# Turning x on TensorE instead of loading it twice, and making kernel groups 2 and 3 in chunks 0 to 3

### What is the reference?

```python
u_m = u * mask[:, None, :]
kernel = _get_kernel(log_dt, C, log_A_real, A_imag, Lq)
y = irfft(rfft(u_m, 2 * Lq) * rfft(kernel, 2 * Lq))[..., :Lq]
y = (y + u_m * D[:, None]) * mask[:, None, :]
x = x + y
x = x + einsum("bnr,bor->bno", einsum("bni,bri->bnr", x, B1[id1]), A1[id1])
x = x + einsum("bnr,bor->bno", einsum("bni,bri->bnr", x, B2[id2]), A2[id2])
x = x + transpose(einsum("bct,bcd->bdt", x, w[id3])) + biases[id3]
```

### What does the change do?

The load of x in plain order goes, with its buffer `xt`. After the convolution of a chunk TensorE multiplies both float16 parts of the reversed x by a reversing matrix into PSUM bank 6, and the merge under the mask, the rounding and the split work on that bank. The bank is single: the turn of chunk n waits for the split of chunk n - 1. Reversed x gets five slots in place of three, all loaded ahead. The tables of group 2 are made before chunk 0 and its products follow chunk 0; group 3's angles are in chunk 1, its tables in chunk 2 and its products in chunk 3. The loads of Toeplitz pairs wait for the stored block that a channel lies in, no longer for a whole group. The adapters' product `ps_g` moves from bank 6 to a part of bank 7.

```diff
-XS = 3
-XBS = 3
+XBS = 5
-K_AT, K_TABLES, K_TURNS = (None, None, 3, 8), (None, None, 1, 6), (None, None, None, 4)
+K_AT, K_TABLES, K_TURNS = (None, None, 0, 3), (None, None, None, 2), (None, None, None, 1)
...
-        ps_g = ps[:, 6, 0:4 * R]
+        ps_g = ps[:, K_BANK, 256:256 + 4 * R]
+        x_turns = ps[:, 6, :].rearrange("p (s i t) -> p s i t", s=2, i=2)
+        x_in_time = ps[:, 6, :].rearrange("p (h t) -> p t h", h=BANK_CH)
...
-                for n in range(XS):
-                    to, of = x_group(n)
-                    sp.dma_start(m.xt[:, to, :, :], x[:, of, :, :]).then_inc(first_x_loaded[n], 16)
...
                     for h in channels(q):
-                        if h < GROUPS[1][0] and h % GROUPS[0][1] == 0:
-                            sp.wait_ge(first_k_stored[h // GROUPS[0][1]], 16)
-                    for g in range(1, len(GROUPS)):
-                        if q == first_pair(g):
-                            sp.wait_ge(k_stored, 16 * E * g)
+                        g, e = block_of(h)
+                        sp.wait_ge(k_stored[e], 16 * (g + 1))
                     load_toeplitz(q)
...
-                load_x_back(3)
-                load_x_back(4)
+                load_x_back(5)
...
-                load_x_back(5)
                 for n in range(CHUNKS - 1):
-                    if n % 2 and n // 2 + XS < XCHUNKS:
-                        load_x(n // 2 + XS)
-                    if n % 2 == 0 and n and n // 2 + 2 + XBS < XCHUNKS:
-                        load_x_back(n // 2 + 2 + XBS)
+                    if n in (2, 4):
+                        load_x_back(XBS + n // 2)
...
                     if n >= XHS:
                         act.wait_ge(conv_done, BANK_CH * (n - XHS + 1))
+                        act.wait_ge(x_turned, 2 * (n - XHS + 1))
...
-                    S.activation(by_time(m.x1h, n), x_chunk(n), ACT.Copy).then_inc(x1h_ready, 1)
+                    S.activation(by_time(m.x1h, n), x_in_time, ACT.Copy).then_inc(x1h_ready, 1)
...
                 store_k(act, 1, range(E))
+                trig(2)
+                decay(2)
                 for n in range(CHUNKS):
                     low_y(n)
                     if n == 0:
-                        trig(2)
                         high_x(2)
...
-                    V.copy_predicated(x_chunk(n), m.mask[:].rearrange("p j b h -> p (j b) h"), m.y[:, n % 2, :, :]).then_inc(x1_ready, 1)
+                    dve.wait_ge(x_turned, n + 1)
+                    dve.wait_ge(y_ready, n + 1)
+                    V.copy_predicated(x_in_time, m.mask[:].rearrange("p j b h -> p (j b) h"), m.y[:, n % 2, :, :]).then_inc(x1_ready, 1)
...
                 make_mask(range(J))
+                tables(2)
                 for n in range(CHUNKS):
                     keep(n)
...
+                def turn_x(n):
+                    if n == 0:
+                        pe.wait_ge(reverse_ready, 1)
+                    else:
+                        pe.wait_ge(x1l_ready, n)
+                    slot, first = n // 2 % XHS, n % 2 * 2
+                    for side in range(2):
+                        for part in range(2):
+                            for a in range(2):
+                                last = PE.matmul(x_turns[HALF * a:HALF * (a + 1), side], m.reverse[:, side, :],
+                                                 m.xhl[:, slot, part, first:first + 2, JB * a:JB * (a + 1)],
+                                                 start=(part == 0), stop=(part == 1), skip_group_check=True)
+                    last.then_inc(x_turned, 1)
...
                 for n in range(CHUNKS):
                     convolve(2 * n)
                     convolve(2 * n + 1)
+                    turn_x(n)
```

More of the change, by code:

```diff
@@ L57 @@
 _WIDTHS = (("step_c", TC), ("step_a", TC), ("phase", 1), ("half_pi", 1), ("sign", 1), ("t_of", J), ("row_t", 1), ("row_w", 1),
-           ("lag0", TC), ("eye2", H), ("q_scale", P), ("mix", 4 * R), ("ident", P), ("ident_b", P), ("ident_a", P))
+           ("lag0", TC), ("eye2", H), ("q_scale", P), ("mix", 4 * R), ("reverse", P), ("ident", P), ("ident_b", P), ("ident_a", P))
 COL, _at = {}, 0
@@ L73, in channels, with block_of @@
     return low, low + 2
-def first_pair(g):
-    return min(q for q in range(H // 2) if max(channels(q)) >= GROUPS[g][0])
+def block_of(h):
+    g = max(g for g in range(len(GROUPS)) if GROUPS[g][0] <= h)
+    return g, (h - GROUPS[g][0]) // GROUPS[g][1]
 def shape_constants():
@@ L98, in shape_constants @@
     c[:, COL["q_scale"]] = own * np.where(layer == 0, 1 / A_SCALE**2, 1 / A_SCALE)[:, None]
+    c[p, COL["reverse"].start + HALF * (p // HALF) + HALF - 1 - p % HALF] = 1.0
     c[p, COL["ident"].start + p] = 1.0
@@ L130, in storage @@
     m.ident = sb("ident", [P, P], F16)
+    m.reverse = sb("reverse", [P, 2, HALF], F16)
     m.mask = sb("mask", [P, J, B, BANK_CH], U8)
@@ L145, in storage @@
     m.x_back = sb("x_back", [P, XBS, BANK_CH, 2 * JB], F32)
-    m.xt = sb("xt", [P, XS * XC // BANK_CH, JB, BANK_CH], F32)
     m.xhl = sb("xhl", [P, XHS, 2, BANK_CH, 2 * JB], F16)
@@ L190, in over_steps, with program @@
     return const(m, name).unsqueeze(1).broadcast_to([P, E * GROUPS[g][1], TC])
-def program(nc, x, x_back, par, d_skip, consts, ids, b_tab, a_tab, w_tab, out):
+def program(nc, x_back, par, d_skip, consts, ids, b_tab, a_tab, w_tab, out):
     V, S, PE, GP = nc.vector, nc.scalar, nc.tensor, nc.gpsimd
@@ L204, in program @@
             sem(n) for n in ("consts_loaded", "par_loaded", "d_loaded", "ids_loaded", "mix_loaded"))
-        first_x_loaded, x_loaded = ([sem(f"{n}{s}") for s in range(XS)] for n in ("first_x_loaded", "x_loaded"))
         first_x_back_loaded, x_back_loaded = ([sem(f"{n}{s}") for s in range(XBS)] for n in ("first_x_back_loaded", "x_back_loaded"))
         toep_loaded = [sem(f"toep_loaded{s}") for s in range(TS)]
-        zeros_ready, pad_stored, k_stored = sem("zeros_ready"), sem("pad_stored"), sem("k_stored")
-        first_k_stored = [sem(f"first_k_stored{e}") for e in range(E)]
+        zeros_ready, pad_stored = sem("zeros_ready"), sem("pad_stored")
+        k_stored = [sem(f"k_stored{e}") for e in range(E)]
         dve_step, angles_made = sem("dve_step"), sem("angles_made")
@@ L213, in program @@
         rates_ready, par_ready = sem("rates_ready"), sem("par_ready")
-        d_ready, ident_ready = sem("d_ready"), sem("ident_ready")
+        d_ready, ident_ready, reverse_ready = sem("d_ready"), sem("ident_ready"), sem("reverse_ready")
         decay_args, turns_u, turns_v = sem("decay_args"), sem("turns_u"), sem("turns_v")
@@ L218, in program @@
         xh_ready, xl_ready = sem("xh_ready"), sem("xl_ready")
+        x_turned = sem("x_turned")
         conv_done, y_low, y_ready, x1_ready, x1h_ready, x1l_ready = (sem(n) for n in ("conv_done", "y_low", "y_ready", "x1_ready", "x1h_ready", "x1l_ready"))
@@ L282, in store_k @@
                 src = m.khl[TC * e:TC * (e + 1), 0:q, :, :].rearrange("a q c s -> a q (c s)")
-                eng.dma_start(dst, src).then_inc(k_stored if g else first_k_stored[e], 16)
+                eng.dma_start(dst, src).then_inc(k_stored[e], 16)
         with nc.Block() as block:
@@ L345, in load_x_back @@
                     gp.dma_start(m.x_back[:, n % XBS, :, :], x_back[:, n * BANK_CH:(n + 1) * BANK_CH, :]).then_inc(x_back_loaded[n % XBS], 16)
[L347 to L350, removed]
                 GP.memset(m.zeros[:], 0.0).then_inc(zeros_ready, 1)
@@ L409, in high_k @@
                     act.wait_ge(k_done, g + 1)
-                    if g == 1:
+                    if g:
                         for e in range(E):
-                            act.wait_ge(first_k_stored[e], 16)
-                    elif g:
-                        act.wait_ge(k_stored, 16 * E * (g - 1))
+                            act.wait_ge(k_stored[e], 16 * g)
                     S.activation(m.khl[:, 0:GROUPS[g][1], :, 0], k_bank(g), ACT.Copy).then_inc(k_high, 1)
@@ L460, in _ @@
                 act.wait_ge(rest_loaded, 16)
+                S.activation(m.reverse[:].rearrange("p s r -> p (s r)"), const(m, "reverse"), ACT.Copy).then_inc(reverse_ready, 1)
                 S.activation(m.ident[:], const(m, "ident"), ACT.Copy).then_inc(ident_ready, 1)
@@ L476, in _ @@
                     high_x1(n)
-                    if n == 0:
-                        decay(2)
                     for k in range(QUADS):
@@ L675, in keep @@
                     V.tensor_tensor(m.y[:, n % 2, :, :], conv_part(n, 0), m.y[:, n % 2, :, :], ALU.add).then_inc(y_ready, 1)
[L676 to L680, removed]
+                    dve.wait_ge(x_turned, n + 1)
                     dve.wait_ge(y_ready, n + 1)
-                    V.copy_predicated(x_chunk(n), m.mask[:].rearrange("p j b h -> p (j b) h"), m.y[:, n % 2, :, :]).then_inc(x1_ready, 1)
+                    V.copy_predicated(x_in_time, m.mask[:].rearrange("p j b h -> p (j b) h"), m.y[:, n % 2, :, :]).then_inc(x1_ready, 1)
                 def low_x1(n):
```

(8 more changed lines are left out.)

### Where does the old version spend its time?

One profiled execution on the slowest core, in us unless ns is written; L12 is line 12 of the kernel. 1 busy time (PEld: TensorE's weight loads), 2 busy tenths in 40 slices (PEclk: granted clock), 3 DMA queues, 4 the chain that ended last, 5 costly groups with the idle time before them and its releaser, 6 DMA issues.

```text
span 216.4 us, 6412 instructions; the slowest of 8 cores (206.4 to 216.4 us)
## 1 busy us (share of the span) xinstructions
PE 127.7 (59%) x2832; PEld 110.0 (51%) x2832; DVE 144.7 (67%) x281; ACT 84.9 (39%) x119; POOL 26.6 (12%) x34
## 2 busy tenths in 40 slices
PE   0000101953645619936979866585865929999982
PEld 0000001852644619926968765575765928575640
DVE  4899997985942124996597991697452765677561
ACT  2153180086211417257831232822342433445441
POOL 0476302100000000002400500310000000000000
PEclk9999999998879955995696999796797996999999
DMA  5999949939999946999991351899990000224324
GB/s 106 250 304 307 228 136 189 247 89 194 245 238 211 242 107 130 211 260 252 247 277 61 112 182 18 208 233 245 229 215 11 3 3 3 97 100 171 124 97 194
DMA packets 15037, 36.66 MB, mean 169 GB/s; under 512 B 6370, under 2 KB 6562, under 8 KB 15010
## 3 DMA queue, kind: packets, MB, share of 16 engines
q1 hardware_dynamic: 10018, 26.31, 49.1%
q0 software_dynamic: 2848, 9.71, 15.8%
q10 hardware_dynamic: 2144, 0.25, 0.9%
HBM read 31.76 MB, written 4.49 MB: 168 GB/s over the span
## 4 chain that ended last, share of the span: by engine, by line
PE 31%; DVE 31%; DMA 16%; issue 13%; ACT 5%; ACTq 1%; SPq 0%; DVEq 0%
DMA toep<-k_rows 10%; PE ps L827 10%; DMA k_rows<-khl 5%; PE ps L889 4%; PE ps L838 3%; PE ps L846 3%; PE ps L944 2%; DVE xt L682 2%; DVE y L675 2%; PE ps L938 2%; PE ps L952 2%; DVE bt L691 2%; PE ps L901 2%; DVE xhl L668 2%; DVE work L547 1%
## 5 line engine op out<-in xcount | busy, mean ns | idle before, releaser
L827 PE MATMUL ps<-xhl,toep 64*128 64x32 f16 (+11 forms) x2048 | 66.2, 225 | 34.5 <-issue 20.3
L827 PEld LDWEIGHTS ps<-xhl,toep 64*128 64x128 f16 x2048 | 61.6, 104 | 39.1 <-issue 34.5
L675 DVE TENSOR_TENSOR y<-ps,y 128x512 f32<-128x512 f32 x16 | 11.0, 690 | 25.5 <-ACT y L447 25.4
L451 ACT ACTIVATE x<-xt 128x512 f16<-128x512 f32 x16 | 10.1, 632 | 35.7 <-DVE xt L682 35.7
L447 ACT ACTIVATE y<-ps 128x512 f32<-128x512 f32 x16 | 9.4, 590 | 35.4 <-PE ps L827 35.3
L798 PE MATMUL ps<-k_v,k_u 128*32 128x32 f32 x128 | 2.4, 216 | 35.1 <-DVE k_v L630 32.7
L798 PEld LDWEIGHTS ps<-k_v,k_u 128*32 128x32 f32 x128 | 1.8, 126 | 35.3 <-issue 25.4
L702 DVE SCALAR_TENSOR_TENSOR a_hl<-work,a_hl 64x1024 f16<-64x1024 f32 x8 | 11.9, 1482 | 7.2 <-ACT a_hl L440 6.7
L686 DVE TENSOR_TENSOR x<-xt,x 128x512 f16<-128x512 f32 x16 | 11.0, 687 | 4.9 <-ACT x L451 4.9
L682 DVE COPY_PREDICATED xt<-mask,y 128x512 f32<-128x512 uint8 x16 | 11.8, 736 | 1.6
L838 PE MATMUL ps<-const,b_s 128*128 128x128 f32 x64 | 12.4, 373 | 0.0
(11 more groups left out here) (120 smaller groups left out, 229.6 us busy)
## 6 DMA issues: line engine op xcount, KB each, us to landing
toep<-k_rows SPq DMA_DIRECT2D x64, 272.0 KB, 11.6
out<-toep SPq DMA_DIRECT2D x8, 512.0 KB, 2.7
x_back<-in_x_back POOLq DMA_DIRECT2D x5, 512.0 KB, 10.9
xt<-in_x POOLq DMA_DIRECT2D x5, 512.0 KB, 12.0
x_back<-in_x_back SPq DMA_DIRECT2D x3, 512.0 KB, 7.9
xt<-in_x SPq DMA_DIRECT2D x3, 512.0 KB, 15.2
mix<-in_consts SPq DMA_DIRECT2D x1, 512.0 KB
const<-in_consts SPq DMA_DIRECT2D x1, 320.0 KB, 7.1
```

The costliest lines, as they stand in the source:

```text
L451: S.activation(by_time(m.x1h, n), x_chunk(n), ACT.Copy).then_inc(x1h_ready, 1)
L675: V.tensor_tensor(m.y[:, n % 2, :, :], conv_part(n, 0), m.y[:, n % 2, :, :], ALU.add).then_inc(y_ready, 1)
L827: last = PE.matmul(to, m.toep[rows, q % TS, cols, part], xs, start=(d == 0 and part == 0), stop=(d == LAGS - 1 and part == 0))
```

### How fast was the old version?

| | before |
|---|---|
| median of 3 runs | 217.09 us |
| the profiled execution's own time | 218.44 us |
| its span on the slowest core | 216.4 us |
| spans of the eight cores | 206.4 to 216.4 us |
| TensorE busy | 127.7 us (59%) |
| VectorE busy | 144.7 us (67%) |
| ScalarE busy | 84.9 us (39%) |
| moved by DMA | 36.66 MB |

### What did the forecast say?

Transfers were taken to set the pace first (53 to 76 us), VectorE afterwards (100 to 127 us). The sum 217 - 7 - 6 + 3, less a little caution, gave 206 us, range 197 to 217 us.

### Faster or slower?

The edit saved 5.6% of the run time.

The kernel takes 204.81 us, the median of 4 runs (204.04 to 205.90), against 217.09 us before: a ratio of 0.9442, 95% interval 0.9396 to 0.9489, or 12.3 us less. Ratios and their intervals leave out runs in a slower state, in which one die's cores take longer at a lower granted clock, so they need not equal the ratio of the medians. The profiled execution itself took 204.56 us, with a span of 202.7 us on its slowest core, core 6.

The account below looks back on a forecast made before the run.

Parts of the forecast that it names:

- the first term: From 36 to 76 us, 1.5 to 2 MB less traffic, with store and loads landing sooner: 7 us won.
- The second term: Group 3's VectorE work, some 11 us, moves from where VectorE bounds to where it idles: 6 us come back.
- The third term: Eight TensorE matmuls of 128 columns per chunk, 7 to 14 us of work: 3 us counted on the path.
- The way to a slower kernel: Turned x's single bank holds TensorE: 2 us exposed in ten chunks, transfers giving only 13, about 224 us; chance slower 0.17.

### Why the total was right, and one step of the sum was wrong

Two causes together make the gain of 12.3 us (217.1 to 204.8), and neither brings it alone. The kernel before with only the groups made early gained 5.9 us (ratio 0.9728, interval 0.963 to 0.9826). The kernel after with the groups put back late kept 2.0 us (ratio 0.9909, 0.9867 to 0.9951). The sum is 7.9 us, where both together gained 12.2 us by their ratio, and 15.0 us when run again; the other 4 to 7 us come only when both are done. The traces show, for each change alone, a wait behind which its gain is lost:

- With groups 2 and 3 late, SyncE's queue waits over 50 us for stored kernel rows before it may load Toeplitz blocks, and VectorE is still making group 3 in chunks 4 to 6. Loading x once then frees transfers that in part stand idle anyway (0.34 busy from 100 to 130 us), and the turn on TensorE waits for VectorE: 15.3 us (median of the cores, 36 to 170 us), where the kernel after has 1.4 us.
- With groups early but x loaded twice, the Toeplitz loads may run ahead, into full transfers. TensorE then stands still in the middle of convolutions, and goes on when a packet of its own instructions has landed: 22.7 us of such gaps, against 19.0 us in the kernel before and 11.7 us in the kernel after. With the second load put back into the kernel after as mere traffic it took 215.7 us, with gaps of 21.1 us; with the same transfers put after chunk 12 it took 206.5 us beside 204.1 us for the kernel after. So most of the cost lies in where the 4 MB fall, not in their volume.

TensorE's waits for Toeplitz blocks were 10.1 us before; with the groups early alone they were 2.8 us, with x loaded once and the groups late 4.3 us, with both 2.3 us (median of the cores, 36 to 170 us).

How the loss of 9 to 11 us from the put-back traffic splits between instruction packets and Toeplitz blocks that land later was read, not switched: the gaps grow from 11.7 to 21.1 us, the waits for Toeplitz blocks from 2.3 to 6.0 us.

The steps of the prediction:

- It said 206 us, from 217 less 7 for traffic, less 6 for the order, plus 3 for the turn. The total is within its range, with 204.8 us; that it comes so close is in part luck, as the terms were added up as if each were won by itself, and they are not.
- **The step that failed is the first term: 7 us sooner in the stretch from 36 to 76 us, because the store and the Toeplitz loads there would land sooner.** That stretch became slower: chunk 2 ended at 68.8 us in place of 58.4. The store did not land sooner (group 1's four blocks at 44.2 to 46.9 us before and at 44.7 to 46.1 us after), and the bytes were not taken out of the stretch: it moved 8.6 MB before and 9.0 MB after, as Toeplitz loads came forward into the room (medians of the cores). With x loaded once but the groups left late, 1.1 MB did go (7.5 MB), and the chunks there end only 0.4 to 1.3 us sooner (50.3, 57.1 and 65.7 us for chunks 1 to 3, against 51.3, 58.4 and 66.1). With the early groups the traffic is worth 9 to 11 us, but along the whole convolution: when it was put back, 1.7 us were lost by the end of chunk 2, 4.6 by chunk 5 and 10.0 by chunk 15. A DMA share near 1.0 was read as "what is taken out is won"; it isn't, where the order of the work keeps the transfers waiting later. The load of 17.2 us in the chain was not directly behind the store of 10.3 us either: 9 us of other pieces lie between them.
- The second term, 6 us for the order, had the size of the change alone and half of the mechanism: making the groups early gained 5.9 us with x loaded twice, but 10 to 11 us with x loaded once. It counted VectorE's 11 us that move. What it missed is the queue of SyncE, 58 us of waiting for stored rows in the kernel before, the longest 26 us, which the waits of that queue would have shown. It also put the price too low: with the tables of groups 2 and 3 so early TensorE waits 11.8 us for them before the kernel products (median of the cores, 36 to 170 us), a wait that the kernel before shows on one core of eight, and chunk 2 ends 10 us later, all made up by chunk 5.
- The third term, 3 us for the turn, is neither confirmed nor refuted: with the early groups and the same traffic, the kernel with turn, five slots and waits by block took 215.7 us against 213.6 us without them, but the intervals of the two ratios overlap, and the turn wasn't run by itself. Its work was sized from the wrong columns and still came out in the range of 7 to 14 us, at 11.5 us in all: a chunk's eight matmuls took 0.63 us, 1.07 us at the lower clock, not 0.45 and 0.9 us. The prediction took them for 128 columns, and the profile's form, 128x256, shows 256.
- The way to a slower kernel, TensorE held at the single bank, is real: 15.3 us of it with the groups late, close to the 20 us that were priced. With the early groups 1.4 us are left.

### What carries over to other kernels?

A busy transfer engine is worth relieving where something late waits for it: read the waits of the queue that issues the loads, beside the busy share, and ask what stands in front of it. When two changes each remove one of two waits in a row, testing them singly understates both, here 5.9 and 2.0 us for a pair worth 12. Transfers that have no hurry cost least where the engines are idle: the same 4 MB cost 9 to 11 us in the busy stretch and 1 to 2 us after chunk 12.

### What did the hardware show that was not expected?

TensorE can stand still for its own instructions. With 127 or 128 matmuls and as many weight loads to a 16 KB packet, it stopped at the same matmul numbers on all cores. Of its gaps over 0.25 us at these numbers, in all eight traces, 323 lay where the DMA engines were at least 0.9 busy (over the gap and the microsecond before it), with a median of 2.3 us and the longest 6.7 us; 60 lay where they were under 0.3 busy, with a median of 0.7 us. The sum was 12 to 23 us per kernel, 6 to 11% of the time. In a profile such a gap is called "issue", and lies in the middle of a run of equal matmuls.

The granted TensorE clock rose with the change, from 0.878 (median of the cores of either die) to 0.916 and 0.922, with less standing still before the matmuls. It wasn't varied by itself; the same 2048 convolution matmuls kept TensorE busy for 66.2 us before and 64.1 us after (slowest cores), so what it gave these matmuls is about 2 of the 12 us.
